# Second graph of a two-layer graph and FFN kernel: edge slots packed in columns instead of chunks of four

## The diff under test

In the second graph a tile takes as many slots ("columns") as its highest degree, at least eight, without rounding up to a chunk. During the first FFN's f1 pass SyncE copies the records, DRAM to DRAM, from `slots` to `cols`, one tile behind the other, eight chunks (32 columns, 64 KB) per transfer, each transfer awaited before the next; a later tile overwrites what the one before left over. The loop bounds are loaded ahead of each tile's loop. The second graph then walks `cols` in chunks of four columns, which may belong to two tiles: such a chunk is gathered once and worked twice, with a mask on the scores of the columns of the other tile, once as the closing step of a tile and once as the opening step of the next. A place of the ring is freed by TensorE in each step that does not close a tile. The last tile's finishing moves from the opening step to the closing step, ahead of its messages. To make room in SBUF some tiles share storage, and a memset in f2 moves to a later place. The diff, cut to its core:

```diff
@@ -47,6 +47,8 @@
 HID = 1024
 MT = 106
 LEAST = -(-2 * N // Q) // 2 * 2
+COLS = E + 2 * C * QT
+LOW = 1e37
 KC = HID // 128
 XW = D + 4
 
...
@@ -431,6 +433,7 @@
                 v.tensor_copy(K["rp"][:], whole[:, 1, :])
                 dve.wait_ge(dT_ok, 1)
                 ch.link(v.reduce_max(dmax[:], pD[0:QT, :], axis=AX))
+                v.tensor_scalar(K["col"][:], dmax[:], float(2 * C), None, ALU.max)
                 ch.link(v.tensor_scalar(ci[:], dmax[:], float(C - 1), None, ALU.add))
                 ch.link(v.tensor_scalar(ci[:], ci[:], CLOG, None, ALU.arith_shift_right))
                 v.tensor_scalar(notlast[:], lastp[:], -1.0, 1.0, ALU.mult, ALU.add)
...
@@ -581,6 +584,11 @@
 def groups(eng, K):
 
     return eng.value_load(K["ct"][0:1, QT + 1:QT + 2], min_val=1, max_val=CMAX // 4 - 4)
+
+
+def column_groups(nc, eng, K):
+
+    return nc.s_assert_within(((eng.value_load(K["at"][0:1, QT:QT + 1], min_val=2 * C * QT, max_val=COLS) + 4 * C - 1) >> 4) - 2, 4, COLS // 16)
 
 
 FIRST = 33
...
@@ -682,6 +693,8 @@
         @block.tensor
         def _(pe):
             t_ = nc.tensor
+            pe.wait_ge(wide_ok, 1)
+            t_.matmul(pF[:, 0:QT + 1], colw[:], K["tri"][0:QT, 0:QT + 1], start=True, stop=True).then_inc(pF_ok, 1)
             pe.wait_ge(bxb_ok, 1)
             for h in range(FH):
                 c = slice(h * G, (h + 1) * G)
@@ -697,11 +710,16 @@
             ch = Chain(dve, mch)
             wx = Chain(dve, wch)
             v.memset(ew[:], 0.0).then_inc(ew_zero, 1)
+            v.tensor_scalar(colw[:], K["ones"][0:QT, :], K["col"][:], None, ALU.mult).then_inc(wide_ok, 1)
             v.memset(recT[:], 1.0)
             dve.wait_ge(w_in, 96)
             v.tensor_copy(bxb, over(bx, 2, Q)).then_inc(bxb_ok, 1)
             wx.link(v.tensor_scalar(temp, temp, 0.1, 5.0, ALU.max, ALU.min))
             wx.link(v.reciprocal(temp, temp))
+            dve.wait_ge(pF_ok, 1)
+            v.tensor_copy(K["at"][:], pF[:, 0:QT + 1])
+            wx.link(v.tensor_scalar(K["ends_in"][:], pF[:, 0:QT + 1], -1.0, None, ALU.add))
+            wx.link(v.tensor_scalar(K["ends_in"][:], K["ends_in"][:], CLOG, None, ALU.arith_shift_right))
             dve.wait_ge(w_ok, 1)
             for k in range(2):
                 v.tensor_tensor(g3(wc[:, k, :]), g3(pW[k][:]), over(temp, 2, G), ALU.mult)
@@ -819,6 +837,10 @@
         else:
             sdst, norm, wr, raw = K["sdst"], K["norm1"], K["wr"], K["raw"]
             fin = m.sb(L + "fin", [Q, D])
+            inside = m.sb(L + "inside", [Q, QT + 1])
+            past = m.sb(L + "past", [Q, QT, C])
+            ahead = m.sb(L + "ahead", [Q, QT, C])
+            masks = m.sem(L + "masks")
             turned = m.sb(L + "turned", [128, 2, Q])
             pT = m.ps(L + "pT", [128, 2, 256])
             pG = m.ps(L + "pG", [Q, 512])
@@ -831,12 +853,17 @@
         wr_in = S("wr_in"); turn_ok = S("turn_ok"); turned_ok = S("turned_ok"); routed = S("routed"); kept = S("kept"); moved = S("moved")
         
         row_of = lambda ap: ap.rearrange("p a h -> p (a h)")
+        at = (lambda t, i: i) if first_layer else (lambda t, i: i + t)
+        freed = S("freed")
 
         by_head = lambda ap: ap.rearrange("p (h w) -> p h w" if first_layer else "p (w h) -> p h w", h=H)
         by_chunk_head = lambda ap: ap.rearrange("p a c (h w) -> p (a c) h w" if first_layer else "p a c (w h) -> p (a c) h w", h=H)
         sums = pA[:, 0:MW]
 
         def bounds(eng, t):
+            if not first_layer:
+                last_of = lambda x: eng.value_load(K["ends_in"][0:1, bass.ds(x, 1)], min_val=1, max_val=COLS // C)
+                return 0 if isinstance(t, int) and t == 0 else last_of(t), last_of(t + 1)
             return (eng.value_load(K["ct"][0:1, bass.ds(t, 1)], min_val=0, max_val=CMAX - 2 * WIN),
                     eng.value_load(K["lt"][0:1, bass.ds(t, 1)], min_val=2, max_val=CMAX - WIN))
 
@@ -857,10 +884,11 @@
         with nc.Block() as block:
             @block.sync
             def _(sp):
-                n2 = groups(sp, K)
+                n2 = groups(sp, K) if first_layer else column_groups(nc, sp, K)
 
                 def load(u, r):
-                    sp.dma_start(recs[:, r, :], dr["slots"][:, bass.ds(4 * u + r, 1), :].rearrange("q a c -> q (a c)").bitcast(F32)).then_inc(rec_in[r], 16)
+                    of = dr["slots"][:, bass.ds(4 * u + r, 1), :] if first_layer else dr["cols"][:, bass.ds(4 * C * u + C * r, C), :]
+                    sp.dma_start(recs[:, r, :], of.rearrange("q a c -> q (a c)").bitcast(F32)).then_inc(rec_in[r], 16)
 
                 def relay(u, r):
 
@@ -887,14 +915,15 @@
 
             @block.gpsimd
             def _(pool):
-                n2 = groups(pool, K)
+                n2 = groups(pool, K) if first_layer else column_groups(nc, pool, K)
+                done = msg_ok if first_layer else freed
 
                 def gather(u, first):
                     for r in range(R):
                         pool.wait_ge(rec_in[r], 16 * u + 16)
                         pool.sem_inc(pace, 1)
                         if not first:
-                            pool.wait_ge(msg_ok, 4 * (u - 1) + (r + 1))
+                            pool.wait_ge(done, 4 * (u - 1) + (r + 1))
                             pool.sem_inc(pace, 1)
                         for j in range(C):
                             pool.indirect_dma_start(out=rows[:, r, j, :], out_offset=None, in_=rows_d,
@@ -912,7 +941,7 @@
             @block.tensor
             def _(pe):
                 t_ = nc.tensor
-                n2 = groups(pe, K)
+                n2 = groups(pe, K) if first_layer else None
 
                 def transpose(u, r):
 
@@ -934,10 +963,10 @@
                         last = t_.matmul(pE[:, c:c + 512], recT[:], ew[:].rearrange("p c d -> p (c d)")[:, c:c + 512], start=True, stop=True)
                     last.then_inc(enc_ok, 1)
 
-                def aggregate(i, b):
+                def aggregate(i, b, frees=False):
 
                     pe.wait_ge(msg_ok, i + 1)
-                    pe.sem_inc(pace, 1)
+                    pe.sem_inc(freed if frees else pace, 1)
                     pe.wait_ge(acc_ok, i + 1)
                     pe.sem_inc(pace, 1)
                     for j in range(C):
@@ -974,7 +1003,7 @@
                     before = closes and not (isinstance(t, int) and t == 0)
                     if before:
                         turn(t - 1)
-                    aggregate(i, bass.ds(i % 2, 1))
+                    aggregate(i + t, bass.ds((i + t) % 2, 1), not closes)
                     if before:
                         route(t - 1)
 
@@ -1069,7 +1098,7 @@
                                 last = s.activation(of[:, h, :], of[:, h, :], ACT.Copy, scale=cs[:, h:h + 1])
                             last.then_inc(acc_ok, 1)
                         return
-                    s.activation(al[:, C * H:], mx[:], ACT.Copy)
+                    s.activation(al[:, C * H:], mx[:], ACT.Copy).then_inc(prev_ok, 1)
                     if opens:
                         clear(True)
                     else:
@@ -1105,6 +1134,13 @@
                 v.memset(al[:], 0.0).then_inc(w_zero, 1)
                 v.memset(accf[:], 0.0).then_inc(w_zero, 1)
                 dve.wait_ge(w_zero, 2)
+                if not first_layer:
+                    mc = Chain(dve, masks)
+                    mc.link(v.scalar_tensor_tensor(inside[:], K["ends_in"][:], -float(C), K["at"][:], ALU.mult, ALU.add))
+                    mc.link(v.tensor_tensor(past[:], over(K["iota64"][:, 0:C], 1, QT), over(inside[:, 1:QT + 1], 2, C), ALU.is_ge))
+                    mc.link(v.tensor_tensor(ahead[:], over(K["iota64"][:, 0:C], 1, QT), over(inside[:, 0:QT], 2, C), ALU.is_lt))
+                    mc.link(v.tensor_scalar(past[:], past[:], -LOW, None, ALU.mult))
+                    mc.link(v.tensor_scalar(ahead[:], ahead[:], -LOW, None, ALU.mult))
                 heads = lambda ap: ap.rearrange("p (c h) -> p c h", h=H)
 
                 def products(t, opens):
@@ -1122,9 +1158,9 @@
                     dve.wait_ge(cch, 1)
                     dve.sem_inc(enc_free, 1)
 
-                def messages(i):
-
-                    b2, b4 = bass.ds(i % 2, 1), bass.ds(i % R, 1)
+                def messages(t, i):
+
+                    b2, b4 = bass.ds(at(t, i) % 2, 1), bass.ds(i % R, 1)
                     if first_layer:
                         to, of, by = by_chunk_head(msg[:, b2, :, :])[:, :, :, 0:HD], by_chunk_head(rows[:, b4, :, 0:D]), over(heads(pp[:, 0:C * H]), 3, HD)
                     else:
@@ -1166,12 +1202,16 @@
                         ch.link(v.reduce_sum(sc, prod[:], axis=AX))
                     else:
                         ch = Chain(dve, cch)
-                        take(dve, rows_ok)
+                        if start or not opens:
+                            take(dve, rows_ok)
```

(70 more changed lines are left out.)

## The computation

```python
def _L1_gnn_ref(x, W_u, b_u, W_v, src, dst):
    s_u = x @ W_u.T + b_u
    s_v = x @ W_v.T
    e = s_u[src] + s_v[dst]
    e = jnp.where(e >= 0, e, 0.2 * e)
    m = jax.ops.segment_max(e, dst, num_segments=n_nodes)
    e_exp = jnp.exp(e - m[dst])
    denom = jax.ops.segment_sum(e_exp, dst, num_segments=n_nodes)
    probs = e_exp / denom[dst]
    xh = x.reshape(n_nodes, head_dim, num_heads)
    msg = xh[src] * probs[:, None, :]
    out = jax.ops.segment_sum(msg, dst, num_segments=n_nodes)
    return out.reshape(n_nodes, dim)

x = x + _L0_gnn_ref(_layernorm(x), ...)      # 8 heads, edge features, the same edges
x = x + _L0_ffn_ref(_layernorm(x)[None], ...)  # slice attention
x = x + _L1_gnn_ref(_layernorm(x), L1_gnn_W_u, L1_gnn_b_u, L1_gnn_W_v, src, dst)
x = x + _L1_ffn_ref(_layernorm(x)[None], ...)  # 8 experts, top 2
```

## Where the time went without the edit

| | |
|---|---|
| median of 3 runs | 4083.69 us (4081.59 to 4086.49) |
| profiled execution | 4077.23 us, its span 4075.5 us |
| PE busy | 2987.4 us (73%) |
| VectorE (DVE) busy | 2290.8 us (56%) |
| GpSimd (POOL) busy | 2294.7 us (56%) |
| ScalarE (ACT) busy | 1295.0 us (32%) |
| gathers of graph 1 and graph 2 | 928 and 928 |

### Its profile

One profiled execution on the slowest core, in us unless ns is written; L12 is line 12 of the kernel. 1 busy time (PEld: TensorE's weight loads), 2 busy tenths in 40 slices (PEclk: granted clock), 3 DMA queues, 4 the chain that ended last, 5 costly groups with the idle time before them and its releaser, 6 DMA issues. The chain is left out here.

```text
span 4075.5 us, 69197 instructions
## 1 busy us (share of the span) xinstructions
PE 2987.4 (73%) x12787; PEld 2165.0 (53%) x12788; DVE 2290.8 (56%) x5023; ACT 1295.0 (32%) x5485; POOL 2294.7 (56%) x2343
## 2 busy tenths in 40 slices
PE   4624777788888877989666656566665489999998
PEld 3422444444444444658544444444444388888887
DVE  4534888888888887864355555555555611111111
ACT  1402444444444444432211111111111533333333
POOL 5156777677777772002577777777777523333332
PEclk9857999899999998988777877877777799999999
DMA  8545444344444442000244444444444766665564
GB/s 185 152 92 131 114 115 113 100 106 105 105 105 105 108 108 53 0 2 32 78 112 113 113 113 113 113 112 113 113 113 112 216 186 168 166 170 165 170 174 123
DMA packets 284454, 477.32 MB, mean 117 GB/s; under 512 B 143854, under 2 KB 185660, under 8 KB 283892
## 3 DMA queue, kind: packets, MB, share of 16 engines
q0 software_dynamic: 127312, 321.61, 32.2%
q1 hardware_dynamic: 148203, 151.72, 12.7%
q10 hardware_dynamic: 8880, 3.34, 0.4%
HBM read 426.29 MB, written 50.68 MB: 117 GB/s over the span
## 5 line engine op out<-in xcount | busy, mean ns | idle before, releaser
L945 PE MATMUL g_pA<-g_msg,k_ident 128*128 128x264 f32 (+1 forms) x3712 | 1153.1, 464 | 475.5 <-DVE g_pA L1139 411.6
L945 PEld LDWEIGHTS g_pA<-g_msg,k_ident 128*128 128x128 f32 x3712 | 808.4, 229 | 808.7 <-issue 661.9
L900 POOL DMA_INDIRECT g_rows<-own,g_recs x928 | 879.4, 948 | 333.9 <-issue 262.8
L900 POOL DMA_INDIRECT g_rows<-rows,g_recs x928 | 879.6, 948 | 296.6 <-issue 194.7
L934 PE MATMUL g_pE<-g_ew,g_recT 128*128 128x512 f32 x932 | 515.4, 680 | 242.1 <-DVEq L1123 238.8
L1133 DVE TENSOR_TENSOR g_msg<-g_rows,g_pp 128x1024 f32 (+3 forms) x464 | 571.9, 1233 | 151.4 <-DVEq L84 151.3
L1983 POOL DMA_INDIRECT out<-e_ys,e_goal x102 | 160.6, 1575 | 505.8 <-issue 486.3
L934 PEld LDWEIGHTS g_pE<-g_ew,g_recT 128*128 128x128 f32 x932 | 171.4, 203 | 459.1 <-DVEq L1123 331.2
L2036 PE MATMUL e_pY<-e_w,e_hT 128*128 x1632 | 373.8, 382 | 35.5 <-issue 35.5
L1055 ACT ACTIVATE g_pp<-g_dd 128x32 f32<-128x32 f32 x464 | 95.2, 205 | 918.5 <-ACTq L84 918.5
L2025 PEld LDWEIGHTS e_pH<-e_xT,e_w 128*128 128x128 f32 x3264 | 381.6, 192 | 5.2
(11 more groups left out here) (419 smaller groups left out, 3533.5 us busy)
## 6 DMA issues: line engine op xcount, KB each, us to landing
e_w<-in_L_ffn_W SPq DMA_DIRECT2D x110, 1024.0 KB
g_rows<-own,g_recs POOLq DMA_INDIRECT x928
g_rows<-rows,g_recs POOLq DMA_INDIRECT x928
g_recs<-slots SPq DMA_DIRECT2D x468, 8.0 KB
tok<-e_xall SPq DMA_DIRECT2D x7, 910.0 KB
own<-p_row SPq DMA_DIRECT2D x50, 119.0 KB
p_x<-in_x SPq DMA_DIRECT2D x1, 5600.0 KB
own<-p_x SPq DMA_DIRECT2D x1, 5600.0 KB
```

Of the source, the lines that this page charges most:

```text
L900: pool.indirect_dma_start(out=rows[:, r, j, :], out_offset=None, in_=rows_d, in_offset=bass.IndirectOffsetOnAxis(ap=recs[:, r, 4 * j:4 * j ...
L945: last = t_.matmul(sums, K["ident"][:], of, start=False, stop=(j == C - 1), skip_group_check=True)
```

## Forecast, written ahead of the run

GpSimd's gathers were taken to pace the second graph, with low-degree tiles becoming bound by their chain of steps. 80 us less 25 for that chain, 15 for the copy and about 1 for masks and memset gave 4,044 us, range 3,985 to 4,105.

## Measured

New time over old: 0.9774, so faster.

| | before | after |
|---|---|---|
| median | 4083.07 us | 3991.42 us (3988.12 to 3994.78, 4 runs) |
| ratio | | 0.9774, interval 0.976 to 0.9788 |
| profiled execution, span | 4077.23 us, 4075.5 us | 3988.12 us, 3986.4 us |
| gathers of the second graph | 928 | 864 |
| granted TensorE clock, mean | 0.875 | 0.906 |

The kernel is 92 us faster, more than twice the forecast 39 us. The page of the changed kernel: its groups for the gathers, the additions in PSUM and the messages, which answer to the earlier trace rows. All are of both graphs together except the gather of `rows`, which is the second graph's alone.

A forecast was written before the change was run, and what follows sets the result against it.

The forecast's parts named there:

- The gathers that go: Second graph: 864 gathers instead of 928, taking 80 us off GpSimd's path, to 1,080 us.
- The steps that are worked twice: Second graph: shared chunks worked twice make about 264 steps instead of 232; low-degree tiles' excess costs some 25 us.
- 3.7c + 5.3 us: Second graph: estimated time of a tile of c chunks, against 5.0c of gathering; even at c of about 4.2.
- The finish in the closing step: Second graph: finishing there overlaps with little; a step with the finish takes 6.7 us, one without 3.7 us.
- The way to the other side: Second graph: 4.2 us steps at low TensorE clock, 1,190 us stage; copy 45 us too long; kernel 4,155 us; slower: 0.20.
- The copy: Beside the first FFN pass: some 51 serial 64 KB pieces take 205 to 245 us, outlasting it by 0 to 30, taken 15.
- 1 for masks and memset: The masks and the moved memset were to cost about 1 us.

## Looking back

### Why the forecast was too small

The main cause of the measured gain: in the second graph GpSimd has 64 gathers fewer to issue, 80 us at 1.25 us each, and the steps behind it keep up well enough that only some 23 us of that are lost. With the columns rounded up again to whole chunks, and all else left as changed, the kernel took 4072 us instead of 3991 us, and the gathers spanned 1178 us instead of 1104 us. This term the forecast had nearly right, 55 us against 57 us. It was too small because it charged 15 us for a copy that cost nothing, and because it held everything outside the second graph at its old time, where two stages with unchanged work gave 25 us and the stretches around the gathering 8 us.

**The gathers that go.** The forecast counted 864 from the average rounding of 1.5 slots a tile, and said that each is worth 1.25 us, as the profile before had it. Both came out: 864 gathers, and 0.95 us with 0.30 us until the next.

**The steps that are worked twice.** The forecast took 25 us off for low-degree tiles whose chain of steps is longer than their gathering. Measured: 1104.3 us of gathering against 1080 us for 864 gathers, 24 us. The timeline shows it in the right place: from 2000 to 2500 us GpSimd issued 381 gathers, from 2500 to 3000 us 400. The parts of that estimate were off and cancelled out by luck. A step that has its rows took 3.35 us, not 3.7, and the closing one with the finish 6.2 us. The 3.7 us came from a stretch of the kernel before in which a set of additions took 3.88 us, not the 2.04 us of full clock. For a tile of c chunks that makes about 3.35c + 6.7 us, against the 3.7c + 5.3 us of the forecast: at 4.2 chunks both are 20.8 us. The constant of 5.3 was too low by the forecast's own figures: 264 steps for 216 chunks are one step more for each of 49 tiles, and with 3.0 us for the finish that gives 6.7. TensorE at the place where the step of 3.7 us was read, in the kernel before:

```profile
2021.20 3.88 PE L945 MATMUL g_pA<-g_msg,k_ident 128*128 x8 [4.78 <-DVE g_pA L1139]
```

**The finish in the closing step.** The forecast said that it overlaps with little, and on VectorE that was so: the closing step took 6.2 us instead of 3.35, 2.8 us more, against the 3.0 us assumed. What it did not see is how much the other place would cost. With the finish back in the opening step the kernel took 4089 us, 97 us more than changed and slower than the kernel before, with the same 864 gathers. In that order the packing brings nothing. The kernel before has this order too, and a clock of 0.79 from 2100 to 3000 us, but with 232 steps instead of 261 its gathers still went out at their full pace, 400 in each 500 us. The opening step is where the sums are copied out, so VectorE waits there already, and TensorE idles for 2.4 us ahead of the opening additions; the finish behind the opening messages adds a second gap of 2.6 us right after them. In the changed kernel the finish makes one gap of 2.6 us, and the additions of the opening step come 0.8 us after the work before. The granted clock from 2100 to 3000 us is 0.77 with the finish there and 0.89 with it in the closing step, a mean between TensorE's two levels of 1.2 and 2.4 GHz. Eight additions then took up to 3.9 us instead of 2.0 us. Filled with idle products, the same order had a clock of 0.94 and took 4028 us, and 62 of its 104 us more of gathering were gone. Tile by tile the wait itself comes to 0.6 to 0.7 us where no addition is slow, an estimated 18 us in all; the greater part is the clock. The Trainium skill (TensorE: Matmul & The Clock Gate, Part 1) says that a gate sets this clock by how busy the array has been of late; these runs agree, as 3000 instructions on TensorE in that stretch instead of 1800 raised the clock from 0.77 to 0.94, though the added products had no result.

**The way to the other side.** The forecast named it: steps of 4.2 us because additions at a low granted clock hold each rescale, and 1190 us of gathering. Something like it happens with the finish in the opening step (1209 us): the slow sets of additions hold the rescales, and a four-step tile can take 20.9 us instead of 16.9. The change avoids it through the place of the finish. The forecast's sum for it was loose: 264 steps of 4.2 us and 49 finishes of the 3.0 us used elsewhere make 1256 us, not 1190, and 30 us of gathering and 45 us of copy on top of 4084 us make 4159 us, not 4155.

**The copy.** Here a step failed: 15 us were taken off because 51 serial transfers at 4.0 to 4.8 us would last longer than the 209 us from the first maximum of the FFN's pass to the copy of its sums. They were issued every 3.0 us, landing after 2.3 us, and were all out within 152 us. The pitch had been read from three serial stores of 24 KB from SBUF, and both of its parts were longer there. The loop loads its table entry between the landing and the next issue, where in the copy the loads for the next tile run beside the transfer. And those stores landed 3.3 us after their issue, while GpSimd's gathers kept the DMA engines 78% busy (317 to 328 us); beside the FFN's pass they were 10% busy, with the copy itself. How the 1.8 us between 4.8 and 3.0 divide was not run; the landings account for 1.0. With the storage and the copy of the change added to the kernel before, the pass stayed at 202.5 us from its first reduction to its last.

**The stages left alone.** And here a term was missing altogether: the forecast held these stages at their old times. Between the two profiled executions the first graph's gathering got 11.4 us shorter and the expert stage 13.5 us, with the same work. The waits of VectorE's first instruction of a step for its own sequencer, from 400 to 1500 us, in the kernel before:

```profile
DVE g_al L1166 <- DVEq L84: 48.7, 45, 1.1
```

and in the changed kernel:

```profile
DVE g_al L1202 <- DVEq L86: 38.2, 45, 0.9
```

45 times each, that is once per tile, where the loop turns to the next one: 1.08 us before, 0.85 us after. From 900 to 1100 us the steps inside a tile take 4.44 to 4.46 us in both (4.54 us the second); the step across the turn takes 8.31 us before and 8.07 us after, and 45 times 0.24 us is the 11 us. In the expert loop it is TensorE's turn from one pair of tiles to the next; its waits for nothing that the profile shows, before:

```profile
PE e_pY L2036 <- issue: 35.5, 48, 1.1
```

and after:

```profile
PE e_pY L2100 <- issue: 19.8, 39, 1.3
```

The storage of the change alone leaves both stages as they were (1219.6 and 783.7 us). Storage and five instructions on VectorE ahead of graph 1, whose results nobody reads, give 1209.0 and 773.2 us, and 18 us in all. So these gains belong to the program's instructions, not to what they compute. That their place in memory does it is only argued. The Trainium skill (Runtime: NRT & Kernel Launch, Instruction fetch mechanics) states that an engine's instructions come in blocks of 16 KiB and that a taken branch out of the blocks at hand waits for a fetch. That the gain in graph 1 is at loop turns only would fit, but the DMA queues speak against a fetch at each turn. The profile has two queues for instructions, and in the kernel with the storage alone they carry four packets from 400 to 1500 us, for 45 turns:

```profile
q14 instruction: 3, 0.02, 0.0%
q8 instruction: 1, 0.02, 0.0%
```

With the five instructions more they carry as many, and none in either kernel from 800 to 1400 us, where the turn costs 0.24 us less all the same. Unless VectorE's fetches don't appear in these queues, the cause is another one, and it stays open. Why the expert loop, which TensorE sets, gains when only VectorE has more instructions stays open too.

**The sum.** Forecast: 55 less 15 less 1 for masks and memset, 39 us. Measured between the profiles: 57 from the gathering and nothing for the copy, 5 from the steps behind the last gather, 3 in the FFN (the storage alone gave 3.5 there), 11 and 13 in the stages left alone, 89 us. The direction and the main mechanism were right, the 24 us for the steps worked twice by luck. The size missed by 50 us: 15 for the copy, 25 for the stages left alone, 8 for the stretches around the gathering, and 2 for the gathering itself. The steps that failed are the charge for the copy and the assumption that the other stages keep their times.

### What to carry to other kernels

When one engine issues at a fixed pace, fewer issues pay in full only while the chain behind it keeps up, and in this kernel that chain's speed hung on TensorE's gaps: another engine's serial work right beside a point where TensorE already waited added a second gap of 2.6 us, and the granted clock of the stage fell from 0.89 to 0.77. So look at TensorE's gaps before choosing where such work goes. Read a serial transfer's pitch from a loop that hides its table loads as the new one will and has as little traffic beside it, or leave the charge out where the stage beside it is as long as the estimate. And before a gain of half a per cent is put down to a change, look at the stages it doesn't touch: here they gave a quarter of it.

### What the runs showed of the hardware

Fourteen idle 128x128 products a tile, which add work and no result, made a kernel 60 us faster (4088.88 to 4028.48 us) by lifting the granted clock of one stage from 0.77 to 0.94. Five small instructions on VectorE ahead of a loop nest changed the cost of each turn of the first graph's loop over tiles by 0.24 us (8.32 to 8.08 us for the step across it) and the kernel by 18 us (4073.83 to 4055.46 us), with no packet on the profile's instruction queues from 800 to 1400 us in either. A DRAM-to-DRAM transfer of 64 KB landed 2.3 us after its issue, beside an FFN pass that leaves the DMA engines idle. In the kernel before, 24 KB stores from SBUF took 3.3 us while gathers kept the DMA engines 78% busy, and a 64 KB store with nothing beside it took 1.6 us.
